# Eleven half-width shared pieces moved behind the experts' loop of a mixture-of-experts block

**Profiler page.** How to read it: one execution, slowest core, us unless ns; L and a number is a source line. 1 busy time by engine, 2 the same in 40 slices (tenths; PEclk the granted TensorE clock), 3 DMA queues, 4 the chain that set the end, 5 groups by cost and what they waited for, 6 DMA issues and landing times.

```text
span 157.5 us, 2966 instructions
## 1 busy us (share of the span) xinstructions
PE 131.9 (84%) x884; PEld 98.3 (62%) x884; DVE 94.8 (60%) x452; ACT 59.0 (37%) x159; POOL 63.4 (40%) x91
## 2 busy tenths in 40 slices
PE   6957999998999938885999986899999499999300
PEld 2427986666888625554867752576666399999200
DVE  0396299976999696775967038333442796007960
ACT  0355467853687311011136650344354200000770
POOL 6083036659930000000004645767777670003850
PEclk9995699999999995555589999999999999999975
DMA  3990000000860075000364111228311004990046
GB/s 109 240 277 2 0 0 4 2 0 0 294 245 0 0 147 132 0 0 6 108 192 115 30 45 22 44 62 99 56 51 48 27 9 105 219 212 0 0 117 149
DMA packets 16692, 12.48 MB, mean 79 GB/s; under 512 B 1644, under 2 KB 15598, under 8 KB 16674
## 3 DMA queue, kind: packets, MB, share of 16 engines
q1 hardware_dynamic: 11490, 6.89, 17.2%
q0 software_dynamic: 1600, 3.61, 9.1%
q10 hardware_dynamic: 3584, 1.77, 5.4%
HBM read 7.37 MB, written 5.05 MB: 79 GB/s over the span
## 4 chain that ended last, share of the span: by engine, by line
PE 68%; DVE 14%; ACT 4%; DMA 3%; POOL 3%; issue 3%; DVEq 1%; ACTq 0%; POOLq 0%
PE bank L1048 12%; PE bank L1092 9%; PE bank L1053 8%; PE bank L978 6%; PE bank L1177 6%; PE bank L1068 4%; PE bank L1166 4%; PE bank L1167 3%; PE bank L996 3%; DMA x_in<-in_L_attn_x 3%; PE bank L1005 3%; PE bank L1020 2%; DVE reached L785 2%; DVE same L820 2%; PE bank L1208 2%
## 5 line engine op out<-in xcount | busy, mean ns | idle before, releaser
L386 POOL TENSOR_TENSOR rstd<-var,half 128x4 f32<-128x4 f32 x16 | 17.0, 1063 | 33.9 <-DVE var L627 23.6
L978 PE MATMUL bank<-idle 128*128 128x512 bf16 x87 | 23.0, 404 | 2.3 <-DVE idle L633 1.2
L538 ACT ACTIVATE gu<-bank 128x256 f32<-128x256 f32 x32 | 12.5, 391 | 30.3 <-PE bank L1053 30.1
L1048 PE MATMUL bank<-hT,w1s 128*128 128x256 f32 x64 | 23.3, 450 | 0.0
L1053 PE MATMUL bank<-hT,w3s 128*128 128x256 f32 x64 | 22.1, 430 | 0.0
L433 POOL DMA_INDIRECT xg<-htab,idx x15 | 15.0, 998 | 6.9 <-POOL idx L429 3.9
L447 POOL DMA_INDIRECT ytab<-ye,dst x15 | 15.6, 1041 | 5.2 <-issue 3.4
L429 POOL CAST idx<-tokf 128x3 int32<-128x3 f32 x5 | 1.2, 231 | 40.8 <-DVE junk L904 40.8
L1092 PE MATMUL bank<-w2m,gu 128*128 128x128 f32 x128 | 14.5, 276 | 2.3 <-DVE gu L947 2.3
L1092 PEld LDWEIGHTS bank<-w2m,gu 128*128 128x128 f32 x128 | 14.4, 192 | 2.4 <-issue 2.4
L978 PEld LDWEIGHTS bank<-idle 128*128 128x128 bf16 x87 | 8.7, 104 | 11.2 <-issue 3.7
(11 more groups left out here) (163 smaller groups left out, 224.3 us busy)
## 6 DMA issues: line engine op xcount, KB each, us to landing
ytab<-zeros POOLq DMA_DIRECT2D x8, 256.0 KB, 4.3
htab<-h SPq DMA_DIRECT2D x4, 264.0 KB, 4.6
y<-ytab ACTq DMA_DIRECT2D x2, 512.0 KB, 7.9
y<-ytab SPq DMA_DIRECT2D x2, 512.0 KB, 9.4
out<-x_in SPq DMA_DIRECT2D x7, 128.0 KB, 2.5
w1e<-in_L_ffn_ew SPq DMA_DIRECT2D x5, 128.0 KB, 2.0
w3e<-in_L_ffn_ew SPq DMA_DIRECT2D x5, 128.0 KB, 2.2
w2e<-in_L_ffn_ew SPq DMA_DIRECT2D x5, 128.0 KB, 2.2
```

The costliest lines, as they stand in the source:

```text
L386: g_.tensor_tensor(rstd[k][:, q], var[k][:, q], half[:], ALU.pow).then_inc(s_r[k], 1)
L538: s_.activation(gu[:, at, half_], bank[UP_BANK[u]][:, 0:256], ACT.Silu)
L978: t_.matmul(bank[bank_][:], idle[:, 0:128], idle[:], start=True, stop=True)
L1048: t_.matmul(bank[UP_BANK[u]][:, 0:256], w1s[:, k // HB, 128 * (k % HB):128 * (k % HB) + 128], hT[:, at:at + 256], start=True, stop=True)
```

**Timings so far.**

| what | value |
|---|---|
| median of 3 runs (lowest to highest) | 159.47 us (157.16 to 162.23) |
| profiled execution: its time, its span | 159.59 us, 157.5 us |
| mean granted TensorE clock over the span | 0.895 |
| TensorE busy | 131.9 us (84%) |
| VectorE busy | 94.8 us (60%) |
| ScalarE busy | 59.0 us (37%) |
| GpSimd busy | 63.4 us (40%) |

**Reference program.**

```python
    def _L0_ffn_ref(x, gate_w, gate_b, ew1, ew3, ew2, sw1, sw3, sw2):
        import math
        import jax, jax.numpy as jnp
        import numpy as np
        B, T, D, H, E, K, S = (4, 512, 128, 256, 16, 2, 2)
        ROUTE_SCALE = 1.0

        def _swiglu(x, w1, w3, w2):
            return jax.nn.silu(x @ w1) * (x @ w3) @ w2
        Bx, Tx, Dx = x.shape
        flat = x.reshape(-1, Dx)
        N = flat.shape[0]
        n_experts = gate_w.shape[1]
        logits = flat @ gate_w
        scores = jax.nn.softmax(logits.astype(jnp.float32), -1) + gate_b
        _, topi = jax.lax.top_k(scores, K)
        weights = jnp.take_along_axis(logits, topi, axis=-1) * ROUTE_SCALE
        weights = weights.astype(flat.dtype)
        capacity = math.ceil(N * K / n_experts * 1.25)

        def per_expert(gid, w1, w3, w2):
            match = topi == gid
            assigned = match.any(-1)
            w_tok = jnp.sum(jnp.where(match, weights, 0.0), -1)
            wm = jnp.where(assigned, w_tok, -jnp.inf)
            vals, idx = jax.lax.top_k(wm, capacity)
            valid = assigned[idx]
            xs = flat[idx]
            y = _swiglu(xs, w1, w3, w2) * jnp.where(valid, vals, 0.0)[:, None]
            return (idx, y)
        idxs, ys = jax.vmap(per_expert)(jnp.arange(n_experts), ew1, ew3, ew2)
        out = jnp.zeros_like(flat).at[idxs.reshape(-1)].add(ys.reshape(-1, Dx))
        shared = jax.vmap(lambda w1, w3, w2: _swiglu(flat, w1, w3, w2))(sw1, sw3, sw2)
        out = out + shared.mean(0)
        return out.reshape(Bx, Tx, Dx)
...
    x = L0_attn_x
    x = x + _layernorm(_L0_attn_ref(_layernorm(x, axis=-1)), axis=-1)
    x = x + _layernorm(_L0_ffn_ref(_layernorm(x, axis=-1), L0_ffn_gate_w, L0_ffn_gate_b, L0_ffn_ew1, L0_ffn_ew3, L0_ffn_ew2, L0_ffn_sw1, L0_ffn_sw3, L0_ffn_sw2), axis=-1)
    return x
```

**Patch.** The last eleven pieces (21 to 31) leave their place between the first two prefixes and the others, and are issued behind the experts' loop, in front of the shared downs. They use banks 3 and 5, which the experts' up projections use in the loop, instead of 4 and 7. ScalarE's activations of these pieces move behind its part of the loop in the same way. VectorE's products, which stood behind one wait for all 32 pieces, now wait for two pieces each.

```diff
--- before.py
+++ after.py
@@ -33,6 +33,7 @@
 PAIRS = 2 * NT
 HALF_UPS = 32
 BEFORE_SEARCH = 13
+BEFORE_EXPERTS = BEFORE_SEARCH + len(BITS) + 2
 SU = S * HB
 ZEROED = 64
 AHEAD = 4
@@ -221,7 +222,8 @@
 
         P_BANK = ((0, 1, 2), (3, 5, 6))
         G_BANK, U_BANK = (1, 2), (3, 5)
-        UP_BANK = [(0, 1, 3, 5)[u % 4] if u < BEFORE_SEARCH + len(BITS) - 1 else (4, 7)[u % 2] for u in range(HALF_UPS)]
+        UP_BANK = [(0, 1, 3, 5)[u % 4] if u < BEFORE_SEARCH + len(BITS) - 1 else
+                   ((4, 7) if u < BEFORE_EXPERTS else (3, 5))[u % 2] for u in range(HALF_UPS)]
 
 
         GATE_PARTS, GATE_BANK = ((0, 3), (3, 4)), (2, 4)
@@ -538,7 +540,7 @@
                 s_.activation(gu[:, at, half_], bank[UP_BANK[u]][:, 0:256], ACT.Silu)
                 s_.activation(upc[:, at, half_], bank[UP_BANK[u]][:, 256:512], ACT.Identity).then_inc(s_sil, 1)
 
-            for u in range(HALF_UPS):
+            for u in range(BEFORE_EXPERTS):
                 activate_up(u)
 
             n = in_use(ac)
@@ -574,6 +576,8 @@
                 weigh(j, k)
 
             places(ac, n, expert)
+            for u in range(BEFORE_EXPERTS, HALF_UPS):
+                activate_up(u)
             scattered(ac, n)
             load_results(ac, 1)
             for b in range(B - 1):
@@ -942,8 +946,8 @@
 
             places(dv, n, expert)
 
-            dv.wait_ge(s_sil, HALF_UPS)
             for at in range(4 * SU):
+                dv.wait_ge(s_sil, 2 * at + 2)
                 v.tensor_tensor(gu[:, at, :], gu[:, at, :], upc[:, at, :], ALU.mult).then_inc(s_gu, 1)
 
             def end_stats(b):
@@ -1147,7 +1151,6 @@
                 keep_clock(P_BANK[(k + 1) % 2][0], 4)
 
             prefixes(0, 0), prefixes(1, 1)
-            ups(done_ups + 3, HALF_UPS)
             places(pe, n, prefixes_and_clock, 2)
 
             def transpose_gathered(j, k):
@@ -1190,6 +1193,7 @@
 
             places(pe, n, expert)
             pe.wait_ge(s_eg, 2 * n + START)
+            ups(BEFORE_EXPERTS, HALF_UPS)
             pe.wait_ge(s_w2m, 1)
             for c in range(4):
                 pe.wait_ge(s_gu, SU * (c + 1))
```

**Estimate beforehand.** The prediction took the token search followed by the experts' loop as the path where the change acts. It summed +10.27 + 0.3 - 2.27 - 6.8 = +1.5 us to 161.0 us, between 158.0 and 164.5 us.

**Outcome.** Run time went up by 5.4%.

| | median | lowest to highest |
|---|---|---|
| before | 158.92 us | 157.16 to 162.23 |
| after | 167.12 us | 166.13 to 167.47 |

The change makes the kernel slower: ratio 1.0545, 95% interval 1.0434 to 1.0655, where 161.0 us and a range of 158.0 to 164.5 us were forecast. The profiled execution of the kernel after took 166.13 us, its span 164.0 us.

The account below looks back on a forecast made before the run.

Parts of the forecast that it names:

- Third prefix and tokens: Token search ahead of the experts' loop: VectorE's 7.50 us wait goes, so third prefix, tokens and experts come up to 7.5 us earlier.
- So the loop ends about 6.8 us earlier: End of the experts' loop: up to 7.5 us earlier start, less 0.7 us, leaves about 6.8 us.
- took 0.7 us off: Experts' loop: GpSimd's gathers, 4.53 us per expert, are close to the loop's pace, so later rows may land just late; an estimate.
- Pieces behind the loop: Between loop and shared downs: pieces keep 10.27 us, plus 0.3 us for ScalarE, and hide a 2.27 us gap.
- The downs and the tail: Behind the pieces: the downs keep 14.53 us and the tail is as before.
- the strongest way to slower: Longer, thinner token stage: clock falls to half speed, about 3 us more, kernel 164.0 us; slower by over 2% 0.27.

**Why the prediction was wrong.**

**The main cause.** The kernel got 8.20 us slower, and not 1.5 as forecast, because the experts' loop, which now starts 6.94 us earlier, ran into the two buffers for an expert's weighed rows. The third expert's rows may be written only when the first expert's scatter has landed, and GpSimd issues that scatter behind the gathers of all five experts. The loop came forward by 6.94 us against the first prefix, the first scatter only from 108.71 - 81.32 = 27.39 to 105.71 - 80.21 = 25.50 us, by 1.89 us: before, GpSimd waited only 1.80 us for the third expert's tokens, and the rest of its queue is gathers, 4.53 us per expert. The fourth down projection came 22.19 us behind the loop's start instead of 18.35 (3.84 us of stall), and the rest of the loop took 9.11 us instead of 6.75, because TensorE's clock had fallen to 0.50 in the idle stretch (2.36 us). Together the loop grew by 6.20 us and ended only 0.74 us earlier than before. The other stages (the pieces behind the loop, the earlier start, the tail) come to 8.44 - 6.94 - 0.09 = +1.41 us; with the loop's 6.20 that makes the 7.61 us by which the two traces differ from the first prefix to the end (83.79 and 76.18 us). With four buffers and nothing else changed the loop took 25.86 us, and the kernel 159.29 us, beside 157.53 us for the kernel before on the same chip.

**Third prefix and tokens, up to 7.5 us earlier, as the pieces no longer stand ahead of them: right.** The time from the first prefix to the first expert fell from 16.83 to 9.89 us, and to 9.23 us in executions that kept the full clock there.

**"So the loop ends about 6.8 us earlier": the step that failed.** It ended 0.74 us earlier. The step counted GpSimd's gathers and took 0.7 us off for them. That was the right size (with four buffers the loop was 0.76 us longer than before), partly by luck: the later rows were expected to land late, and 0.53 us of it was a wait for the second expert's. But the step followed only the loads into the loop. The scatters stand in the same queue behind the gathers, and free the buffers that the loop writes to. The kernel before had the sign of it: the first scatter's last part was issued from 111.35 to 112.29 us and the copy that needs its buffer began at 114.17 us. Only 1.88 us lay between them, and the landing took part of that; yet the forecast let the copy come 6.8 us earlier without asking when the scatter would. The scatters of the kernel before took 2.3 us in the median from issue to landing:

```profile
ytab<-ye,dst POOLq DMA_INDIRECT x15, 2.3
```

So the copy had 114.17 - 111.35 - 2.3 = 0.52 us to spare, and by an estimate from these rows it would come 6.8 - 1.80 - 0.52 = 4.5 us late. It came 4.40 us late (110.52 us, where 2.45 us behind the start of the third down, as before, would be 106.12 us).

**Pieces behind the loop, their full time less the gap that they fill, +8.3 us: right.** Between the loop's end and the shared downs 2.27 us became 10.71 us, +8.44 us. The downs and the tail stayed (31.98 and 31.89 us).

**The clock.** As the strongest way to slower the forecast priced a fall of the clock in the token stage, about 3 us. It did fall there in the trace after (0.50 from 84 to 86 us), but that cost 0.66 us (9.89 us from the first prefix to the first expert, against 9.23), and nothing in the end: in the execution with 16 idle matmuls put into the stall, which kept the full clock in the token stage, the loop started 0.65 us earlier and the fourth down still came 32.01 us behind the first prefix, against 32.08. The fall that counted came in the stall and was its consequence: with those idle matmuls the clock stayed at 1.00, the last part of the loop took 6.76 us instead of 9.11, and the kernel 163.15 us. The Trainium skill, "TensorE: Matmul & The Clock Gate", section "HAM oscillation — how this bites in real kernels", describes the same pattern, a clock that drops when TensorE waits for a DMA; this trace agrees (the wait comes here by way of ScalarE and VectorE), with 0.00 us of work from 110 to 112 us and a clock of 0.50 behind it.

**What the sum would have been.** With the stall taken away by four row buffers, the terms as forecast add up in the trace: 77.84 us from the first prefix to the end against 76.18 us before, +1.66 us, where +1.5 us was the forecast. The move of the pieces itself is near neutral; the two buffers turned it into a loss.

**What to carry to other kernels.**

When a change starts a loop earlier, follow every engine whose queue feeds the loop or frees its buffers, and compare by how much each of them comes forward: here the loop came 6.94 us forward and the engine that empties its output buffers 1.89 us. A wait that is nearly bare before (a copy that starts less than 2 us behind the last instruction of the scatter that frees its buffer) is the next limit, and a stall of TensorE costs its own length and the slower clock behind it (here 3.84 and 2.36 us). Before work is moved out of a gap, see how much of the gap it filled for free: with four of these eleven pieces (3.7 us of work) put back in front of the third prefix, the loop started 10.13 us behind the first prefix, where without them it started at 9.23 to 9.89 us, so they cost 0.9 us or less where they stood.

**What the runs showed of the hardware.**

- The end of a GpSimd DMA row is not the landing: in the trace after the last part of the first scatter is shown from 108.35 to 109.29 us, and ScalarE is released by it only at 110.52 us. The Trainium skill, "Perfetto Trace Analysis", section "DMA Instruction — SWDGE (GPSIMD)", says that this row ends when the descriptors are made, not when the data has moved; the trace agrees, by 1.23 us.
- The granted clock of an early stage differs from execution to execution without any change to its code. The stretch from 10 to 20 us before, after, and in the kernel before with four row buffers, which all run the same code there:

```profile
10.00:20.00 10.00, 7.94 (x44) 7.71 (x45) 5.50 (x34) 5.86 (x14) 2.79 (x4) 0.66 0.15 40
```

```profile
10.00:20.00 10.00, 8.85 (x63) 8.62 (x64) 6.63 (x40) 6.10 (x15) 3.05 (x3) 0.83 0.12 31
```

```profile
10.00:20.00 10.00, 8.56 (x68) 7.60 (x68) 7.86 (x49) 7.14 (x18) 3.20 (x4) 1.00 0.12 32
```

At 0.66, 0.83 and 1.00, TensorE worked 7.94, 8.85 and 8.56 us of these 10. The first prefix came at 81.32, 80.21 and 76.53 us, so comparisons of whole spans carry several us that no change made.
